# Reordering the batch stages of a linear-attention and mixture-of-experts kernel on three engines

## The edit

The same instructions are issued in another order on TensorE, VectorE and ScalarE. On TensorE a step was T, M, Q, rank, O, KV, and is now M(s-1), KV(s), T(s+1), O(s-1), rank(s-2), Q(s+1). On VectorE, K and the attention sums move one step earlier in the count, Q is made a batch ahead, and selection and row numbers (sel, slots) follow a step after the ranks' input. On ScalarE the normalized rows for the experts (xf) come a step later than their deviations, and the input's normalization is always two batches ahead, at the end of the step. The tables of the work in between are replaced.

```diff
--- before.py
+++ after.py
@@ -499,9 +499,8 @@
                                                bias=nb2[:, q % R, j:j + 1], scale=rs2[:, t:t + 1])
                 ins.then_inc(S["xf"], 1)
 
-            LOGS = {(0, "cT"): 1, (1, "rs2"): 2, (2, "rs2"): 3, (5, "v"): 4, (6, "ln2"): 5, (7, "ln2"): 6}
-            AHEAD = {(0, "lx"): 1, (1, "ms"): 2, (2, "lx"): 3, (3, "lx"): 4, (3, "rs2"): 5, (5, "cT"): 6, (6, "cT"): 7, (7, "xf"): 8,
-                     (8, "lx"): 9, (8, "ms"): 10, (9, "xf"): 11, (10, "cT"): 12, (11, "ln2"): 13, (13, "cT"): 14, (14, "rs2"): 15}
+            LOGS = {(0, "cT"): 2, (1, "cT"): 3, (5, "lx"): 4, (8, "lx"): 5, (11, "lx"): 6}
+            AHEAD = {(0, "cT"): 2} | {(step, "rs2"): step + 2 for step in range(1, NB - 2)}
 
             def exponentials(part):
                 act.wait_ge(T["zs"], part + 1)
@@ -526,22 +525,19 @@
             nc.scalar.activation(wall[:, 2 * D:2 * D + DE], banks[5][:, 0:DE], ACT.Copy).then_inc(c_wc, 1)
             act.wait_ge(c_w, 4)
             nc.scalar.activation(bias_bc[:, D:], banks[6][:, 2 * E:3 * E], ACT.Copy).then_inc(c_wc, 1)
+            first_deviations(1)
+            xn_of(1)
             for s in STEPS:
-                at(v_copy, s - 1)
-                at(x_logits, s - 1)
-                in_between(s, "v")
-                if s > 0:
-                    at(xnT_copy, s)
+                at(m_copy, s - 1)
+                at(v_copy, s)
+                at(x_logits, s)
+                in_between(s, "lx")
+                at(xnT_copy, s + 1)
                 in_between(s, "cT")
-                in_between(s, "lx")
-                at(log_of, s - 2)
-                in_between(s, "ln2")
-                at(deviations_of, s - 2)
+                at(xf_of, s - 2)
+                at(log_of, s - 1)
+                at(deviations_of, s - 1)
                 in_between(s, "rs2")
-                at(m_copy, s - 1)
-                in_between(s, "ms")
-                at(xf_of, s - 2)
-                in_between(s, "xf")
                 if s == NB:
                     exponentials(0)
 
@@ -731,10 +727,8 @@
                 nc.vector.tensor_tensor(ez[:, t, :], ez[:, t, :], rs2[:, t].unsqueeze(2).to_broadcast([P, n, E + K]),
                                         ALU.mult).then_inc(T["zs"], 1)
 
-            STATS = {(0, "den"): (1,), (0, "x1"): (2,), (1, "st2"): (3,), (1, "ix"): (4,), (1, "s1"): (5, 6), (2, "slots"): (7,),
-                     (3, "den"): (8,), (3, "s1"): (9,), (4, "den"): (10,), (4, "slots"): (11,), (5, "den"): (12,), (6, "den"): (13,),
-                     (6, "s1"): (14,), (7, "x1"): (15,)}
-            OFFSETS = {(0, "x1"): 1, (1, "xb"): 2, (2, "sel"): 3, (5, "ix"): 4, (8, "ix"): 5, (8, "sel"): 6}
+            STATS = {(0, "q"): (4, 5, 6)} | {(step, "q"): (step + 5,) for step in range(2, NB - 5)}
+            OFFSETS = {(0, "k"): 2, (1, "s1"): 3, (5, "s1"): 4, (8, "s1"): 5, (11, "s1"): 6}
 
             def in_between(s, after):
                 for q in STATS.get((s, after), ()):
@@ -765,33 +759,32 @@
             dve.wait_ge(c_dve, 14 + len(SOON))
             nc.vector.tensor_tensor(pick[:, :, :], iota_e[:, 0:NB].unsqueeze(1).to_broadcast([P, NB, NB]),
                                     iota_e[:, 0:NB].unsqueeze(2).to_broadcast([P, NB, NB]), ALU.is_equal).then_inc(c_dve, 1)
+            first_moments(1)
+            q_of(0)
+            first_moments(2)
+            first_offsets(1)
+            first_moments(3)
             for s in STEPS:
-                at(den_of, s - 2)
-                in_between(s, "den")
-                at(zz_of, s - 2)
-                at(x1_of, s - 2)
-                in_between(s, "x1")
-                at(k_of, s - 1)
-                at(st2_of, s - 2)
-                in_between(s, "st2")
-                at(top_of, s - 2)
-                at(ag2_of, s - 2)
-                at(index_of, s - 2)
-                in_between(s, "ix")
-                at(onehot_of, s - 2)
-                at(seen_first, s - 2)
+                at(k_of, s)
+                in_between(s, "k")
+                at(den_of, s - 1)
+                at(zz_of, s - 1)
+                at(x1_of, s - 1)
+                at(sel_of, s - 2)
+                at(st2_of, s - 1)
+                at(top_of, s - 1)
+                at(slots_of, s - 2)
+                at(ag2_of, s - 1)
+                at(index_of, s - 1)
+                at(onehot_of, s - 1)
+                at(seen_first, s - 1)
                 in_between(s, "s1")
-                at(nb2_of, s - 2)
-                at(add_bias, s - 1)
-                in_between(s, "xb")
-                at(q_of, s)
+                at(add_bias, s)
+                at(nb2_of, s - 1)
+                at(q_of, s + 1)
+                at(tag_of, s - 1)
+                at(seen_second, s - 1)
                 in_between(s, "q")
-                at(sel_of, s - 2)
-                in_between(s, "sel")
-                at(tag_of, s - 2)
-                at(seen_second, s - 2)
-                at(slots_of, s - 2)
-                in_between(s, "slots")
                 if s == EARLY + 2:
                     early_blocks()
                 if s == NB - 1:
@@ -1121,14 +1114,17 @@
             mm(banks[5][:, 0:DE], wqkv_sb[:, 2, :], woT[:, :], start=True, stop=True).then_inc(c_w, 1)
             pe.wait_ge(d_bcol, 16)
             mm(banks[6][:, 2 * E:3 * E], bias_col[:, 0:1].to_broadcast([P, P]), wall[:, 3 * D + E:], start=True, stop=True).then_inc(c_w, 1)
+            q_of(0)
             for s in STEPS:
+                at(m_of, s - 1)
+                if s == 1:
+                    q_of(1)
+                at(kv_of, s)
+                at(xn_transposed, s + 1)
+                at(o_of, s - 1)
+                at(rank_of, s - 2)
                 if s > 0:
-                    at(xn_transposed, s)
-                at(m_of, s - 1)
-                at(q_of, s)
-                at(rank_of, s - 2)
-                at(o_of, s - 1)
-                at(kv_of, s)
+                    at(q_of, s + 1)
                 if s == EARLY + 1:
                     counts_of(EARLY, banks[6][:, 0:E], "early_ps")
```

## The computation

```python
x = L0_attn_x                                # 16 x 256 x 128, f32
# attention on h = layernorm(x)
q, k, v = split(h @ W_qkv.T)
q, k = relu(q) + 1e-6, relu(k) + 1e-6
kv = einsum('bnd,bne->bde', k, v)
z  = 1 / (einsum('bnd,bd->bn', q, k.sum(axis=1)) + 1e-6)
x  = x + einsum('bnd,bde,bn->bne', q, kv, z) @ W_out.T + b_out
# experts on g = layernorm(x)
probs = softmax(g @ router_w)                # 16 experts
w, idx = top_k(probs, 2)                     # dropped above the capacity
y = down(silu(gate(g)) * up(g)) per expert   # 128 x 128 each
x = x + sum over the two choices of w * y
```

## Where the time went without the edit

| what | value |
|---|---|
| time, median of 3 runs | 259.68 us (257.13 to 260.86) |
| profiled execution: time, span | 260.91 us, 259.1 us |
| busy in the span: PE, DVE, ACT, POOL | 158.8, 152.9, 98.5, 139.9 us |
| mean granted TensorE clock | 0.787 of full |
| clock in 8 to 28, 28 to 48, 48 to 68, 68 to 88, 88 to 108 us | 0.91, 0.83, 0.83, 0.74, 0.74 |
| stages of one step on TensorE at the higher clock (M, Q, O, KV) | 0.76, 0.43 to 0.59, 0.59 to 0.76, 1.0 to 1.1 us |
| the same at the lower clock | 1.33, 0.85, 1.33, 1.93 us |
| rank, both clocks; T at the higher clock | about 0.5; 0.43 us |
| xn (normalization of a later batch), M's copy on ScalarE | 0.87, 0.27 us |
| one indirect transfer of a batch on GpSimd, start to start | 1.27 us, four a batch |
| first start and last end of these transfers | 20.98 us, 122.8 us |

### Its profile

The page is one execution under the profiler, slowest core; times in us unless marked ns, Lnnn a source line. Parts: engine busy times, 40 slices in busy tenths (PEclk is TensorE's granted clock), DMA queues, the critical chain, the costliest instruction groups (busy, mean ns, idle before and its releaser), DMA issues.

```text
span 259.1 us, 4190 instructions
## 1 busy us (share of the span) xinstructions
PE 158.8 (61%) x914; PEld 129.9 (50%) x915; DVE 152.9 (59%) x747; ACT 98.5 (38%) x316; POOL 139.9 (54%) x154
## 2 busy tenths in 40 slices
PE   7677487377377568526685948649668495674000
PEld 7455355155255346316474847549558494474000
DVE  5589588558456646854741924835547274546544
ACT  4667356367335434434332323422424141322000
POOL 3006656555745744767355766657656766637500
PEclk9989779869957957955899579986968959579555
DMA  3999201101101231111334324326432745501973
GB/s 86 264 298 288 64 31 42 51 31 35 53 31 41 74 92 35 51 41 51 78 98 116 93 71 120 100 86 178 114 96 62 227 112 186 132 25 47 247 191 99
DMA packets 33144, 26.79 MB, mean 103 GB/s; under 512 B 4668, under 2 KB 29505, under 8 KB 33120
## 3 DMA queue, kind: packets, MB, share of 16 engines
q1 hardware_dynamic: 24944, 16.35, 24.4%
q0 software_dynamic: 4352, 8.47, 9.7%
q10 hardware_dynamic: 3824, 1.71, 2.3%
HBM read 14.57 MB, written 12.47 MB: 104 GB/s over the span
## 4 chain that ended last, share of the span: by engine, by line
PE 40%; issue 18%; ACT 10%; another core or an unknown queue 10%; DVE 10%; DMA 6%; POOL 2%; SPq 1%; ACTq 1%; DVEq 1%; POOLq 0%; PEldq 0%
PE kv_ps L1074 7%; PE bank L1207 7%; PE kv_ps L1195 6%; PE bank L1195 6%; PE bank L1097 5%; PE bank L1089 3%; DMA expert_results<-ye,dst 2%; PE bank L1178 2%; PE bank L1080 2%; POOL expert_results L426 2%; DVE ksb L629 1%; DVE hT L878 1%; DMA yg<-expert_results 1%; ACT xf L498 1%
## 5 line engine op out<-in xcount | busy, mean ns | idle before, releaser
L426 POOL DMA_INDIRECT expert_results<-ye,dst x72 | 74.0, 1028 | 47.3 <-ACT ye L570 28.6
L412 POOL DMA_INDIRECT expert_rows<-xf,slots x64 | 63.3, 988 | 56.1 <-ACT xf L498 25.8
L1207 PE MATMUL bank<-ew,hT 128*128 128x128 f32 x112 | 21.8, 326 | 13.8 <-DVE hT L878 12.6
L1089 PE MATMUL bank<-vsb,ksb 128*128 128x145 f32 x64 | 13.7, 341 | 24.2 <-DVE ksb L629 12.2
L878 DVE TENSOR_TENSOR hT<-sg,kv_ps 128x256 f32<-128x256 f32 x18 | 7.5, 417 | 32.6 <-ACT sg L559 23.3
L1207 PEld LDWEIGHTS bank<-ew,hT 128*128 128x128 f32 x112 | 18.0, 229 | 16.2 <-DVE hT L878 13.0
L1089 PEld LDWEIGHTS bank<-vsb,ksb 128*128 128x128 f32 x64 | 9.7, 208 | 28.9 <-issue 14.7
L1195 PE MATMUL kv_ps<-xeT,ew 128*128 128x128 f32 x112 | 20.6, 343 | 4.5 <-issue 4.5
L1074 PE MATMUL kv_ps<-wall,xnT 128*128 128x288 f32 x64 | 22.9, 490 | 0.0
L570 ACT ACTIVATE ye<-bank 128x256 f32<-128x256 f32 x36 | 13.8, 385 | 21.9 <-PE bank L1207 8.7
L1195 PEld LDWEIGHTS kv_ps<-xeT,ew 128*128 128x128 f32 x112 | 18.5, 250 | 6.4 <-issue 5.8
(11 more groups left out here) (171 smaller groups left out, 338.1 us busy)
## 6 DMA issues: line engine op xcount, KB each, us to landing
xe<-expert_rows SPq DMA_DIRECT2D x72, 65.0 KB
yg<-expert_results SPq DMA_DIRECT2D x16, 256.0 KB, 3.6
xs<-in_L_attn_x_dram SPq DMA_DIRECT2D x2, 768.0 KB, 7.8
out_dram<-yg ACTq DMA_DIRECT2D x11, 128.0 KB, 2.2
expert_results<-ye,dst POOLq DMA_INDIRECT x72
expert_rows<-tailrows SPq DMA_DIRECT2D x17, 65.0 KB
expert_rows<-xf,slots POOLq DMA_INDIRECT x64
out_dram<-yg SPq DMA_DIRECT2D x5, 128.0 KB
```

The lines of the kernel that those rows point to most:

```text
L412: nc.gpsimd.indirect_dma_start(out=xbuf, out_offset=bass.IndirectOffsetOnAxis(ap=slots[:, col:col + 1], axis=0), in_=xf[:, t, :], in_offse ...
L426: nc.gpsimd.indirect_dma_start(out=y2, out_offset=bass.IndirectOffsetOnAxis(ap=dst[:, v:v + 1], axis=0), in_=ye[:, v, :], in_offset=None, ...
L1089: ins = mm(banks[4][:, 0:DE + 1], ksb[:, q % R, j, :], vsb[:, q % R, j, :], start=(j == 0), stop=(j == TB - 1))
L1207: ins = mm(banks[4 + p % 2][:, u * D:(u + 1) * D], hT[:, p % 2, u * P:(u + 1) * P], weights_of(i, 2 * p + u)[:, 2 * D:], start=True, stop= ...
```

## Timing with the edit

Change in run time: +2.6%.

The changed kernel takes 266.41 us against 261.92 us (medians of ten runs each; the 259.68 us told above is the median of the first three of the ten runs before). Their difference is 4.5 us. The ratio of the fast runs, those within 1.5% of each kernel's fastest, is 1.0256 with a 95% interval of 1.0187 to 1.0324, so the change is slower.

What follows compares the result with a forecast made beforehand. Quick batch steps were taken as one serial loop over three engines, others as held by TensorE's lower clock or pauses. Quick steps lose 3 us, lower-clock steps win 5, pauses return 2, the first step costs 1: 256.5 us (248 to 264).

Steps and rivals of the forecast that it cites:

- GpSimd's scatters, 5.1 to 5.5 us a batch, allow this: Batch phase: GpSimd's scatters leave room for the forecast net gain of about 3 us, the expert phase beginning that much earlier.
- Quick steps: Batch phase, steps not at the lower clock or paused: 4.79 us becomes 5.1; nine or ten lose 3 us together.
- the new loop: ScalarE and VectorE, V copy through K, sums, row numbers, logarithm, normalization and M's copy: 5.1 us against 4.79 us.
- The pauses: Batch steps with a pause of about 2 us, releaser unknown: partly absorbed by TensorE's slack, giving back about 2 us.
- TensorE at the lower clock: Batch phase at half clock: TensorE's own work, about 6.9 us a step, sets the pace, without waits on top.
- the steps at the lower clock: About a third of the batch phase: five or six steps win about 1 us each, 5 us together.
- The rival of the prediction: Batch phase: pauses not absorbed, new loop holds every step at 6.9 us; phase grows 6 us, 266 us; over 2% slower: 0.17.

## Looking back

### Why the prediction was wrong

The forecast was 256.5 us (248 to 264), a little faster; the changed kernel took 266.41 us, 1.0256 times the kernel before.

**The main cause.** The batch phase ends with GpSimd's 64 scatters, and the change hands them their row numbers later. With the row numbers put ahead of K again (and the ranks, which they need, ahead of the transposes), the changed kernel took 1.0072 times the kernel before (1.003 to 1.0114) instead of 1.0256 (1.0187 to 1.0324). With only the row numbers put a step later, the kernel before took 1.031 times its time (1.024 to 1.038). In the traces of the change the first scatter starts at 23.64 us instead of 20.98, the last at 127.17 instead of 121.80, the scatters themselves are as long as before (63.1 and 63.3 us busy), and the idle time ahead of them grew from 56.1 to 61.7 us. All but the experts' first two turns of eight blocks wait for the last scatter.

**The step that failed: "GpSimd's scatters, 5.1 to 5.5 us a batch, allow this".** The prediction gave the batch phase 6.5 us a step, named the scatters, which are shorter, and let them follow whatever the steps do; that they could be fed later it put at nothing. Over sixteen batches they are 82 to 88 us plus every wait for input, from 20.98 to 122.8 us: a chain as long as the batch phase. A stage that feeds it later costs time even if the steps don't grow: in the changed kernel the last V copy starts 1.5 us later and the last scatter 5.4 us later; with the weights of Q, K and V zeroed in both kernels, the last V copy starts 1.8 us earlier with the change and the last scatter still 3.1 us later. The prediction priced the row numbers as 0.4 us in VectorE's loop; what counts is that in the changed order they also stand behind K and the sums of later batches. At 104 to 108 us of the changed kernel this is plain:

```profile
104.16 0.42 DVE L625 TENSOR_SCALAR ksb<-kv_ps 128x256 f32<-128x256 f32 x1 [4.32 <-remote]
...
106.42 0.20 DVE L709 TENSOR_REDUCE slots<-sel 128x4 uint32<-128x64 f32 x1
...
107.43 0.97 POOL L412 DMA_INDIRECT expert_rows<-xf,slots  x1 [3.85 <-DVE slots L709]
```

K of a later batch waits 4.32 us and starts at 104.16 us, the row numbers behind it start at 106.42 us, and 1.0 us later GpSimd's next run begins.

**Quick steps: mis-sized, in the wrong direction.** The sum over ScalarE and VectorE gave 5.1 us for the new loop against 4.79 us. It added durations where starts count: the stages here begin before the recorded end of the one ahead of them (M's copy at 28.64 us, while the normalization ahead of it ends at 28.72 us). From V copy to logarithm it took 3.18 us instead of 3.4, then 0.43, 0.78 and 0.17 us instead of 0.53, 0.87 and 0.27. That makes 4.56 us in the first steps, and it was 4.55 us on average when the scatters of every token's second choice were put off behind all batches, against 5.05 us for the kernel before with the same scatters put off. There the order does what it is made for: 68.3 instead of 75.7 us for fifteen steps.

**The pauses: wrong owner.** The prediction let the pauses of about 2 us whose releaser the profile does not know fall partly into TensorE's slack, worth 2 us. They come near the end of a long run of scatters, most often where an instruction waits for TensorE, and they grew: such waits on ScalarE and VectorE sum to 27.1 us between 20 and 80 us, against 13.3 us before. The changed kernel has six runs of eight between 23 and 104 us (the last with a gap of 0.95 us in its middle), each with such waits; the kernel before has four of eight, each with such waits, and between them four of four with none. While a pause lasts, V, K and the sums stand still, so row numbers come late and GpSimd idles about 4 us. Then quick steps of 4.56 us, shorter than the 5.1 us of a batch's four scatters, bring the next row numbers before GpSimd is through, which reads as the reason why the next two batches again form a run of eight. That took back the whole gain of the quick steps: 98.5 us for fifteen steps against 97.4. With half of the scatters put off, which cuts the runs to two, no such wait is left in the batch phase.

**Live operands are not the reason.** With zeroed weights for Q, K and V, one execution each, the late completions stayed, the last V copy started at 106.22 us instead of 109.20, and the changed kernel was still 5 us slower (261.66 against 256.61).

**The clock.** The prediction expected TensorE at the lower clock to set the pace, with about 6.9 us a step. With the joint matmul moved back behind the ranks, the granted clock was 0.56 from 28 to 88 us and steps took 8.6 us; with the runs of scatters cut it was 0.95. The Trainium skill (TensorE: Matmul & The Clock Gate, Part 1) says that the throttled state is the default and that activity releases it. These two traces agree: TensorE ran 145 recorded matmuls in that stretch at 0.56 and 262 at 0.95. In the same stretch it was 0.83 in the changed kernel and 0.80 before, so it gives no reason for pauses that grew there. And where only scatters were put off it rose to 0.95 and 1.00, so here the clock followed the waits more than it made them. No run isolates the 5 us that the forecast let the steps at the lower clock win.

**The rival of the prediction** had the right time, 266 us, but in part by luck. It said that the pauses would not be absorbed, which is so, and that a loop on ScalarE and VectorE would hold every step at 6.9 us, which is not: the runs show a loop of 4.55 us that long runs of scatters interrupt, 6.57 us a step on average, and the steps together grew by 1.1 us and not by 6.

What stays open: by which path a long run of scatters makes other engines' waits end late. It is not TensorE's alone, since twice a VectorE instruction waited 2 us for VectorE's own one before it. Open, too, is how the 1.8 points (about 4.8 us) that the row numbers' place gives back come about: the trace shows the first scatter 1.9 us and the last 1.5 us earlier, and GpSimd's idle time ahead of the scatters hardly less (60.6 instead of 61.7 us), now mostly for the normalized rows, which the change also puts later and which no run put back. With the joint matmul alone moved ahead in the kernel before, 1.0132 (0.9925 to 1.0339) leaves it open whether that part costs anything.

### What to carry to other kernels

Add up the engine that drains a pipeline as one chain, first input to last output, before you call its share of a step slack: 64 scatters at 1.28 us were 82 of the 102 us between the first and the end of the last. When a reordering takes a stage off one engine's loop, ask when its result reaches the chain behind it. And look at what stands next to waits with no known releaser: here the length of GpSimd's runs of scatters told them apart where clocks and operands did not.

### What the hardware showed that was not expected

Near the end of a run of eight indirect transfers from GpSimd, 1.27 us from start to start, copies that waited for TensorE started 2.3 to 5.1 us after the recorded end of the matmuls (69.03 us by the record, a start at 73.27 us by the copy that waited), where with runs of four or two a copy that waited for the joint matmul started about 0.1 us after it. In two traces VectorE waited 2.0 and 2.1 us for its own instruction in the second half of such a run, instead of 0.03 us. Putting off half of these transfers moved the last V copy of the batch phase from 109.20 to 79.02 us (one trace each), with all of TensorE's, VectorE's and ScalarE's work unchanged.
